# Two layer norms of a graph network on one core: the reciprocal standard deviation computed on GpSimd instead of on ScalarE and VectorE

## The diff under test

`mv[:, :, 1]` holds the variances (128 x 4). Before, ScalarE computed `std = sqrt(var + eps)` and VectorE `rstd = 1 / std`. After, GpSimd computes `spread = var + eps` and `rstd = spread ** -0.5`, with a tile of constants -0.5. In the graph stage GpSimd does this for pair i ahead of x1_lo of pair i-2, in the rows stage for pair i-4 behind vs of pair i. GpSimd's and VectorE's streams of these two stages are written out in full instead of using a hardware loop.

```diff
@@ gpsimd
+        nc.gpsimd.memset(neg_half[:, :], -0.5).then_inc(iotas, 1)
...
         def graph(i, par):
+            if valid(i):
+
+                pool.wait_ge(mv_ready, i + 1)
+                nc.gpsimd.tensor_scalar(spread[par][:, :], mv[par][:, :, 1], EPS_LN, None, ALU.add).then_inc(var_ready, 1)
+                pool.wait_ge(var_ready, i + 1)
+                nc.gpsimd.tensor_tensor(rstd[par][:, :], spread[par][:, :], neg_half[:, :], ALU.pow).then_inc(rstd_ready, 1)
             if valid(i - 2):
 
                 pool.wait_ge(x1_high, i - 1)
                 nc.gpsimd.tensor_tensor(x1_lo[par][:, :, :], x1[:, bass.ds(i - 2, 1)].rearrange("p k g d -> p (k g) d"),
                                         x1_hi[par][:, :, :].bitcast(F32), ALU.subtract).then_inc(x1_split, 1)
 
-        stages(pool, NK, 2, 4, graph)
+        for i in range(NK + 2):
+            graph(i, i % 2)
...
+        def normal(i, par):
+
+            pool.wait_ge(zmv_ready, i + 1)
+            ge(pool, res_ready, i - 1)
+            nc.gpsimd.tensor_scalar(spread[par][:, :], mv[par][:, :, 1], EPS_LN, None, ALU.add).then_inc(zvar_ready, 1)
+            pool.wait_ge(zvar_ready, i + 1)
+            nc.gpsimd.tensor_tensor(rstd[par][:, :], spread[par][:, :], neg_half[:, :], ALU.pow).then_inc(zrstd_ready, 1)
...
-        rows(0, 0)
-        rows(1, 1)
-        with pool.Fori(2, NK // 2 - 1, 2) as i:
-            rows(i, 0)
-            rows(i + 1, 1)
-
-        pool.wait_ge(soft_dve, SOFT_ATTN[1])
-        pool.wait_ge(v_ready, NK)
-        with pool.Fori(NK // 2, NK - 1, 2) as i:
-            rows(i, 0)
-            rows(i + 1, 1)
+        for i in range(NK + 4):
+            if i == NK // 2:
+                pool.wait_ge(soft_dve, SOFT_ATTN[1])
+                pool.wait_ge(v_ready, NK)
+            if valid(i):
+                rows(i, i % 2)
+            if valid(i - 4):
+                normal(i - 4, i % 2)
@@ scalar, graph
-            if valid(i):
-                act.wait_ge(mv_ready, i + 1)
-                nc.scalar.activation(std[par][:, :], mv[par][:, :, 1], ACT.Sqrt, bias=eps_ln[:, :]).then_inc(std_ready, 1)
@@ scalar, rows
-            if valid(i - 4):
-                act.wait_ge(zmv_ready, i - 3)
-                nc.scalar.activation(std[par][:, :], mv[par][:, :, 1], ACT.Sqrt, bias=eps_ln[:, :]).then_inc(zstd_ready, 1)
@@ vector, graph
-            if valid(i - 1):
-                dve.wait_ge(std_ready, i)
-                nc.vector.reciprocal(rstd[1 - par][:, :], std[1 - par][:, :]).then_inc(rstd_ready, 1)
...
-        stages(dve, NK, 6, 8, graph)
+        for i in range(NK + 6):
+            graph(i, i % 2)
@@ vector, rows
             if valid(i - 5):
-                dve.wait_ge(zstd_ready, i - 4)
-
+                ge(dve, res_ready, i - 6)
                 if valid(i - 4):
                     dve.wait_ge(z_ready, i - 3)
-                ge(dve, res_ready, i - 6)
-                nc.vector.reciprocal(rstd[1 - par][:, :], std[1 - par][:, :]).then_inc(zrstd_ready, 1)
...
-        stages(dve, NK, 5, 8, rows)
+        for i in range(NK + 5):
+            rows(i, i % 2)
```

More of the change, by code:

```diff
@@ L109, in build @@
     log_adj = sb("all", "log_adj", [P, ET])
-    eps_ln = sb("all", "eps_ln", [P, 1])
     table_load = sb("all", "table_load", [P, 1])
+    neg_half = sb("all", "neg_half", [P, 2 * JT])
     hT_hi = sb("states", "hT_hi", [P, T, B], F32R)
@@ L180, in build @@
     vs = [sb("edges", f"vs{i}", [P, 2 * ET, D]) for i in range(2)]
-    std = [sb("edges", f"std{i}", [P, 2 * JT]) for i in range(2)]
+    spread = [sb("edges", f"spread{i}", [P, 2 * JT]) for i in range(2)]
     rstd = [sb("edges", f"rstd{i}", [P, 2 * JT]) for i in range(2)]
@@ L249, in build @@
     hp_ready, t_ps, y_ready, stats_ready, mv_ready = (sem(s) for s in ("hp_ready", "t_ps", "y_ready", "stats_ready", "mv_ready"))
-    std_ready, rstd_ready, x1_ready, x1_high, x1_split = (sem(s) for s in ("std_ready", "rstd_ready", "x1_ready", "x1_high", "x1_split"))
+    rstd_ready, x1_ready, x1_high, x1_split = (sem(s) for s in ("rstd_ready", "x1_ready", "x1_high", "x1_split"))
     gv_ps, both_high, dst_ready, both_split = (sem(s) for s in ("gv_ps", "both_high", "dst_ready", "both_split"))
@@ L255, in build @@
     vs_ready = sem("vs_ready")
+    var_ready, zvar_ready = sem("var_ready"), sem("zvar_ready")
     yt_ps, yt_ready = sem("yt_ps"), sem("yt_ready")
     o_ps, z_ready, zstats_ready, zmv_ready = (sem(s) for s in ("o_ps", "z_ready", "zstats_ready", "zmv_ready"))
-    zstd_ready, zrstd_ready, zshift_ready, res_ready = (sem(s) for s in ("zstd_ready", "zrstd_ready", "zshift_ready", "res_ready"))
+    zrstd_ready, zshift_ready, res_ready = (sem(s) for s in ("zrstd_ready", "zshift_ready", "res_ready"))
     def ge(eng, s, value):
@@ L406, in _ @@
         nc.gpsimd.iota(iota_ci[:, :], pattern=[[P, JT]], base=0, channel_multiplier=1).then_inc(iotas, 1)
-        pool.wait_ge(iotas, 3)
+        pool.wait_ge(iotas, 4)
         nc.gpsimd.affine_select(out=ident[:, :], in_=ident[:, :], compare_op=ALU.not_equal, fill=1.0,
@@ L693, in _ @@
         nc.vector.memset(ones[:, :].bitcast(F32), 1.0).then_inc(ones_ready, 1)
-        nc.vector.memset(eps_ln[:, :], EPS_LN)
         dve.wait_ge(act_prep, 1)
```

## What the kernel has to compute

```
def _layernorm(x, axis=-1, eps=1e-05):
    m = jnp.mean(x, axis=axis, keepdims=True)
    v = jnp.var(x, axis=axis, keepdims=True)
    return (x - m) / jnp.sqrt(v + eps)

# L1_gnn, for every batch element (src, dst: 256 edges; h: 4 heads)
Xq = (H @ W_lin.T).reshape(bt, n, h, dh)
Xv = (H @ W_val.T).reshape(bt, n, h, dh)
e = einsum('behd,hd->beh', leaky_relu(Xq[:, src] + Xq[:, dst], 0.2), a) + log(A0[src, dst] + EPS)
attn = exp(e - segment_max(e, src)) / segment_sum(exp(e - segment_max(e, src)), src)
Y = segment_sum(attn * Xv[:, dst], src)
return Y @ W_out.T

x = _layernorm(x + L0_gnn(x, adj, ...))
x = _layernorm(x + L1_gnn(x, ..., adj, ...))
```

## Where the time went without the edit

| what | value |
|---|---|
| time, median of 3 | 515.93 us (515.62 to 516.23) |
| profiled execution: span of core 0 | 513.2 us, mean granted TensorE clock 0.969 |
| busy TensorE / weight load | 461.2 us (90%) / 386.3 us (75%) |
| busy VectorE | 382.2 us (74%) |
| busy ScalarE | 309.3 us (60%) |
| busy GpSimd | 194.6 us (38%) |
| graph stage: first and last reciprocal | 370.2 and 434.6 us |
| rows stage: first and last reciprocal | 470.9 and 508.5 us |

### One profiled run, no edit

One profiled execution on the slowest core, in us unless ns is written; L12 is line 12 of the kernel. 1 busy time (PEld: TensorE's weight loads), 2 busy tenths in 40 slices (PEclk: granted clock), 3 DMA queues, 4 the chain that ended last, 5 costly groups with the idle time before them and its releaser, 6 DMA issues. The chain is left out here.

```text
span 513.2 us, 7673 instructions
## 1 busy us (share of the span) xinstructions
PE 461.2 (90%) x2418; PEld 386.3 (75%) x2418; DVE 382.2 (74%) x721; ACT 309.3 (60%) x446; POOL 194.6 (38%) x151
## 2 busy tenths in 40 slices
PE   6999996998799799899999899999279999988992
PEld 5999995766578587678889588887158888977992
DVE  2777776578638648858767548888799999678886
ACT  4667655777645544745345633355867886634897
POOL 3444565255634334243132366444032322123430
PEclk9999999999899899999999999999579999989998
DMA  6612210000000000000000000000122210000223
GB/s 197 196 60 61 51 52 1 1 1 0 0 1 0 0 0 0 0 1 0 2 1 1 0 1 0 1 0 0 42 61 63 63 61 1 0 1 1 86 102 140
DMA packets 8520, 16.06 MB, mean 31 GB/s; under 512 B 1456, under 2 KB 1840, under 8 KB 8240
## 3 DMA queue, kind: packets, MB, share of 16 engines
q1 hardware_dynamic: 8496, 15.75, 9.7%
HBM read 11.56 MB, written 4.19 MB: 31 GB/s over the span
## 5 line engine op out<-in xcount | busy, mean ns | idle before, releaser
L568 ACT ACTIVATE gate<-ps,bias_gate 128x1024 f32<-128x1024 f32 (+1 forms) x115 | 118.4, 1083 | 48.8 <-PE ps L1014 45.9
L847 DVE TENSOR_TENSOR gate<-gate,tanh_c 128x1024 f32<-128x1024 f32 (+1 forms) x31 | 44.6, 1438 | 65.1 <-ACT tanh_c L591 64.4
L1014 PE MATMUL ps<-hT_hi,wl_hi 128*128 128x512 f32 (+2 forms) x230 | 75.2, 409 | 14.6 <-ACT gate L568 11.6
L591 ACT ACTIVATE tanh_c<-cell 128x1024 f32<-128x1024 f32 (+1 forms) x32 | 32.9, 1029 | 75.3 <-DVE cell L843 60.5
L464 POOL TENSOR_TENSOR h_rec_lo<-gate,h_rec_hi 128x1024 fp32r<-128x1024 f32 (+1 forms) x16 | 44.6, 2785 | 83.6 <-DVE h_rec_hi L850 83.6
L468 POOL TENSOR_TENSOR hT_lo<-gate,hT_hi 128x512 f32 (+2 forms) x30 | 48.0, 1622 | 74.2 <-DVE hT_hi L853 74.2
L1014 PE MATMUL ps<-hT_hi,wl_lo 128*128 128x512 f32 (+2 forms) x230 | 73.6, 402 | 0.0
L1014 PE MATMUL ps<-hT_lo,wl_hi 128*128 128x512 f32 (+2 forms) x230 | 69.5, 402 | 0.6 <-POOL hT_lo L468 0.6
L1014 PEld LDWEIGHTS ps<-hT_hi,wl_hi 128*128 128x128 f32 x230 | 42.0, 191 | 30.2 <-ACT gate L568 10.9
L1014 PEld LDWEIGHTS ps<-hT_lo,wl_hi 128*128 128x128 f32 x230 | 43.7, 193 | 12.3 <-POOL hT_lo L468 1.3
L1014 PEld LDWEIGHTS ps<-hT_hi,wl_lo 128*128 128x128 f32 x230 | 44.0, 193 | 10.9
(11 more groups left out here) (162 smaller groups left out, 993.0 us busy)
## 6 DMA issues: line engine op xcount, KB each, us to landing
xs<-in_x SPq DMA_DIRECT2D x32, 256.0 KB, 2.6
out<-res SPq DMA_DIRECT2D x14, 256.0 KB, 2.0
wl_raw<-in_WihT SPq DMA_DIRECT2D x1, 1024.0 KB, 5.0
wl_raw<-in_WhhT SPq DMA_DIRECT2D x1, 1024.0 KB, 5.3
out<-res_last SPq DMA_DIRECT2D x2, 256.0 KB, 2.0
adjT_raw<-in_adjT SPq DMA_DIRECT2D x1, 256.0 KB, 2.8
adj_raw<-in_adj SPq DMA_DIRECT2D x1, 256.0 KB, 2.8
layers_raw<-in_layers SPq DMA_DIRECT2D x1, 192.5 KB, 3.9
```

Of the source, the lines that this page charges most:

```text
L568: nc.scalar.activation(flat(gate[g][par], nw), ps[:, 2 * g:2 * g + 2, 0:nw * HB], GATE_FUNC[g], bias=bias_gate[:, p - 1, r:r + 1]).then_in ...
L591: nc.scalar.activation(flat(tanh_c[par], st["nw"]), flat(cell[cell_slot(st, par)], st["nw"]), ACT.Tanh).then_inc(tanh_ready, 1)
L847: nc.vector.tensor_tensor(go, go, flat(tanh_c[par], nw), ALU.mult).then_inc(h_ready, 1)
L1014: return nc.tensor.matmul(out_, lhsT, rhs, start=start, stop=stop, skip_group_check=True)
```

## Expected

The prediction took TensorE to set the pace in the steady stages, leaving fill, GpSimd's order and tail to move the end. It summed 515.9 + 4 (fill) - 0.5 (tail) = 519.4 us, range 515.6 to 523.0.

## Timing with the edit

Slower: a run takes 2.2% more time than it did.

| | before | after |
|---|---|---|
| time, median of 4 | 515.94 us | 526.87 us |
| ratio, 95% interval | | 1.0221 (1.0195 to 1.0247) |
| span of the profiled execution | 513.2 us | 526.7 us |
| first y of the graph stage to first z of the rows stage | 101.4 us | 113.1 us |
| first z to the end | 45.4 us | 47.2 us |

The kernel became 10.9 us slower. What follows adds up the 13.5 us of these two executions. Up to the first y nothing moved (366.42 and 366.47 us); 11.6 us came in between there and the first z, and 1.8 us behind it.

The account below looks back on a forecast made before the run.

Parts of the forecast that it names:

- TensorE sets the pace in the steady stages: Steady graph and rows stages: TensorE, busy 20.00 of 20.00 us in the graph stage, is the limit; relieving ScalarE and VectorE shortens nothing.
- GpSimd's two operations take 0.7 us from mv to rstd: Norm on GpSimd: from small operations of 0.20 us with 0.1 us between, mv to rstd was estimated at 0.7 us.
- The first rstd comes 0.8 us earlier: Ahead of the first x1: a 1.28 us table load goes, two GpSimd operations replace it, first rstd some 0.8 us earlier.
- x1_lo behind the norm makes the first gather 2.2 us late: Graph stage start: first x1_lo must wait for the third mv, so TensorE's first gather comes at 376.9, not 374.7.
- The fill loses 4 us: Graph stage fill: late gather delays the next y, pairs 2 to 5 pass the longer loop; 4 us late in sum.
- the loop of 9.3 us fits in 9.6: Graph stage once TensorE is saturated: two iterations take about 9.3 us against 9.6 available, just fitting, and nothing is regained.
- In the rows stage vs comes later within its slack: Rows stage: vs comes later too, but within its slack; no loss was counted for it.
- the tail gains 0.5 us: Tail: ScalarE's 0.30 us square root and VectorE's reciprocal go, GpSimd's two operations replace them, 0.5 us gained.
- The way it could end faster: Fill: VectorE absorbs the whole delay, only table load and tail remain, 514.7 us; chance of over 0.2% faster: 0.14.

## Afterwards

### Why the prediction had the direction right and the size wrong

It forecast 519.4 us, 3.5 us slower than before, with a range of 515.6 to 523.0; measured were 526.87 us, 10.9 us slower and outside that range.

**The main cause.** In GpSimd's in-order stream of the graph stage x1_lo of pair i-2 stands behind the norm of pair i, whose power takes 1.04 us. That closes a loop of 10.7 us over two iterations: gather, transposes, head and q on TensorE, qs on ScalarE, lr, stat, x1 and mv on VectorE, add, power and x1_lo on GpSimd, and the next gather but one. An iteration, which took 4.8 us before, takes 5.3. With x1_lo put ahead of the norm, and the power as slow as before, the kernel took 516.97 us instead of 526.87. With a product in place of the power, in the order of the change, it took 518.57; with both edits 512.76, faster than the kernel before the change (515.6). Order and duration cost more together than their sum: the power costs the graph stage 7.6 us in the changed order and 2.5 us with x1_lo ahead.

**TensorE sets the pace in the steady stages, so work taken off ScalarE and VectorE shortens nothing by itself.** This fits the kernel before, but its reading was thin: TensorE was busy 20.00 us of 20.00, and so was VectorE. What speaks for TensorE is that VectorE's reciprocals went and nothing was won: with x1_lo ahead of the norm VectorE has 64 operations in the same 20 us in place of 70, and y still comes every 4.79 us, while x1 grows from 1.97 to 2.02 us beside GpSimd's x1_lo. No run changed TensorE's own work. ScalarE lost 9.3 us of busy time, and nothing came of it. In the kernel after, the loop sets the pace and not TensorE.

**GpSimd's two operations take 0.7 us from mv to rstd.** Wrong: 1.45 us (368.48 to 369.93). I had priced the power like an addition of the same size, 0.20 us; the addition in it took 0.23, the power 1.04.

**The first rstd comes 0.8 us earlier, without the table load.** 0.5 us earlier: 1.99 us from the first mv to rstd before, 1.45 after. The table load of 1.28 us did go.

**x1_lo behind the norm makes the first gather 2.2 us late.** Close: 377.21 in place of 374.74, 2.5 us. Part of that is luck, as two terms were off against each other: the third mv ended 1.35 us earlier than before (374.48 in place of 375.83), not 0.9, and from there to x1_lo it took 1.42 us, not 0.7. The fifth y was 2.6 us late.

**The fill loses 4 us; once TensorE is saturated, the loop of 9.3 us fits in 9.6, and nothing more is lost.** This is the step that failed. The loop is 10.7 us, and in the steady stage TensorE was busy only 18.66 of 20.00 us: the tenth y was 6.4 us late, the last 9.1, the first z of the rows stage 11.6. Two terms of the loop were mis-sized or missing. The power is 0.84 us longer than a product of its shape. With that product in its place, so with the norm as short as I had priced it, lr came every 4.92 us and the kernel took 518.57 us, near the forecast; most of the miss is this price, in this order. And I led the loop from the transposes straight to y and stat, although lr stands between the two on VectorE and waits for q, which TensorE computes behind gather, transposes and head. With lr moved behind mv the period fell from 5.34 to 5.00 us and the kernel took 523.22 us. The 4 us of the fill left out a third thing: while TensorE waited (busy 0.78 us between 384 and 388 us) its granted clock fell back from 1.00 to 0.50, from 388.9 to 392.4 us. It did so in the three kernels with the norm ahead of x1_lo and in none of the others. What ran in those 3.5 us at half the clock would have taken some 1.7 us at the full one; by this estimate that is the most it cost.

**In the rows stage vs comes later within its slack, and the tail gains 0.5 us.** Wrong: from the first z to the end the profile has 1.8 us more. vs would fit, but while it runs VectorE's shift stands still (0.73 us in place of 0.16), and mv behind it, and GpSimd's next norm behind that: 2.77 us a pair against TensorE's 2.62. With the product shift took 0.16 us in every iteration, and the pair 2.62. In the tail the step from mv to shift grew from 0.57 to 1.54 us. With only the rows stage's norm moved the timed runs showed 0.4 us more (ratio 1.0007, 0.9989 to 1.0025), so the executions bear out less of this than the profile.

**The way it could end faster: VectorE takes up the delay in the fill, and only the table load and the tail remain.** (With 0.8 and 0.5 us off 515.9 that gives 514.6 us, not the 514.7 stated.) It did not; it could not start y before the transposes, which stand behind the late gather: it waited 3.6 us for them at the fifth y.

Hardware loops replaced by written-out streams had no part in it: the kernel before with that edit alone took 514.60 us, ratio 0.9982 (0.9962 to 1.0002).

### What to carry to other kernels

When work moves to an engine that runs in order, ask what stands behind it there and how many iterations further on its input is: the wait of the new operation becomes the wait of all behind it. Then write down the whole loop from that engine back to itself, through every instruction that stands in line on each engine, also those that have nothing to do with the data, and compare it with the iterations that it spans. Price an operation by its function, not only by its shape, and where the order can be exchanged, as here with two statements, put the operation with the ready input first.

### What the runs showed of the hardware

- GpSimd's power on 128x4 elements took 1.04 us, add and product on the same shape 0.20 to 0.23 us.
- Some operations of VectorE and GpSimd hold each other up, in both directions, small ones too: shift (four elements a partition) took 0.73 us and ended with GpSimd's vs; the four x1 operations took 1.97 us in the kernel before, where x1_lo fell into them, and 1.09 us after, where it did not; GpSimd's add took 0.58 in place of 0.23 us beside VectorE's lr. Not every pair does: stat took its usual 0.87 us at 375.09 us, beside the power (374.89 to 375.93). The Trainium skill, "SBUF — State Buffer", section "SBUF: two separate sides", says that a GpSimd operation and a VectorE operation that runs in a two-port mode, or has two inputs in SBUF while GpSimd's reads SBUF too, take one shared pair of ports as an exclusive lock, which whichever starts first holds for its whole instruction. This case's trace agrees: shift, with mv and rstd as its two inputs, ended at 489.56 us, vs at 489.55.
- So an operation can lie on the path without a wait in the profile: the time appears as a longer duration of the operation that was held up.
- TensorE's granted clock can fall in the middle of a stage: in the kernel after it was at 1.00 from 382.1 us, TensorE was busy 0.78 us between 384 and 388 us, and from 388.9 to 392.4 us the clock was at 0.50. A pair of gather matmuls took 1.05 us at the lower level and 0.62 us at the upper.
